# Bias rows by identity products, the row maximum beside the root, and a new order in the FFN passage of a six-stage decoder

### What does this kernel compute?

```python
def _L0_xattn_ref(query, key, value, ...):
    ...
    out = out @ Wo.T + bo
    return out

def _L0_ffn_ref(x, w1, conv_w, conv_b, w2):     # 128 -> 512 -> 128
    def act_quant(x):
        scale = 127.0 / jnp.clip(jnp.max(jnp.abs(x), axis=-1, keepdims=True), 1e-05)
        return jnp.clip(jnp.round(x * scale), -128, 127) / scale
    def weight_quant(w):
        scale = 1.0 / jnp.clip(jnp.mean(jnp.abs(w)), 1e-05)
        return jnp.clip(jnp.round(w * scale), -1, 1) / scale
    def bit_linear(x, w):
        return jnp.einsum('bsd,hd->bsh', act_quant(x), weight_quant(w))
    h = bit_linear(x, w1)
    h = depthwise_conv1d(h.transpose(0, 2, 1), conv_w, conv_b)   # 3 taps along the sequence
    h = jax.nn.silu(h.transpose(0, 2, 1))
    return bit_linear(h, w2)

x = _layernorm(x + _L0_attn_ref(x, ...))
x = _layernorm(x + _L0_xattn_ref(x, ctx, ctx, ...))
x = _layernorm(x + _L0_ffn_ref(x, ...))
x = _layernorm(x + _L1_attn_ref(x, ...))
x = _layernorm(x + _L1_xattn_ref(x, ctx, ...))   # k, v = (layer_norm(ctx) @ Wkv), 16 heads share them
x = _layernorm(x + _L1_ffn_ref(x, ...))
return x
```

### What does the change do?

Six things are changed in one diff:

- The bias `bo1` of the cross attention's output is no longer added by DVE; PE puts it down by a product of the identity with the row's copies on all partitions, ahead of the projection. The row `cb` under the taps is put down in the same manner, no longer by one row of ones.
- In `quantised`, DVE subtracts the mean and takes the row maximum of the absolute values before it waits for the root; it scales the maximum and the rows by the root afterwards.
- PE's program transposes tile 0's hidden values before the wide keys' product and tile 1's behind it, and computes the wide values behind the second FFN product.
- ACT copies the transposed hidden values ahead of the wide keys.
- DVE takes the low part of the wide keys (`wide_keys`) after the first `low_parts2` of the next stage. PE waits for it before it writes bank 7 anew.
- Fillers: 18 ahead of tile 1's turn (8 before), 24 ahead of the hidden values' transposition (none before), 8 at the head of the next stage (20 before).

```diff
--- before.py
+++ after.py
@@ -89,7 +89,7 @@
 
 FILL = {
     'start': 10, ('qkv', 1): 1, ('stacks', 0): 28, ('stacks', 1): 1, (0, 0, 0): 49, (0, 0, 1): 8, (0, 0, 5): 8,
-    ('ffn', 1): 8, ('window', 0): 20, ('window', 4): 11, ('to_wide', 0): 8, ('to_wide', 1): 4, ('to_wide', 2): 34,
+    ('ffn', 1): 18, ('ffn', 2): 24, ('window', 0): 8, ('window', 4): 11, ('to_wide', 0): 8, ('to_wide', 1): 4, ('to_wide', 2): 34,
     'norm': 34,
 }
 AT_00 = (0, 2, 3, 4)
@@ -526,11 +526,14 @@
             def out_project(L, t):
 
                 o, w_ = bank(t, P, P), weight(("o0", "o1", "o2")[L])
+                if L == 1:
+                    pe.wait_ge(sig["rows_in1"], 16)
+                    mm(o, ident[:], row("bo1"), start=True, stop=False)
                 if L == 2:
                     pe.wait_ge(sig["remg"], 1)
                     mm(o, REMG[:, tile(t)], w_, start=True, stop=False)
                 pe.wait_ge(sig["zT"], 2 * L + t + 1)
-                mm(o, ZT[:, tile(t)], w_, start=L < 2, stop=True).then_inc(sig["o_ps"], 1)
+                mm(o, ZT[:, tile(t)], w_, start=L == 0, stop=True).then_inc(sig["o_ps"], 1)
 
             def x_transpose(t, ready, n):
                 transpose_tile(X, t, "xT_ps", ready, t + 1)
@@ -558,7 +561,7 @@
             def hidden_bias(t):
 
                 pe.wait_ge(sig["max"], LAYER)
-                mm(bank(2 + t), ones[0:1, :], row("cb")[0:1, :], start=True, stop=False)
+                mm(bank(2 + t), ident[:], row("cb"), start=True, stop=False)
 
             def hidden_tap(t, k):
 
@@ -639,24 +642,28 @@
             for k in range(NK):
                 ins = tr(bank(6, k * P, P), CN[:, k, :], ident[:])
             ins.then_inc(*single("cnT"))
-            pe.wait_ge(sig["cnT"], 1)
-            pe.wait_ge(sig["w_in3"], 16)
-            mm(bank(7), weight("xk"), CNT[:], start=True, stop=True).then_inc(*single("xk"))
-            for k in range(NK):
-                ins = mm(bank(6, k * XD, XD), CNT[:, k * P:k * P + P], weight("xv"), start=True, stop=True)
-            ins.then_inc(*single("xv"))
-            for t in range(NT):
-                keep_warm(("hq", t), 4 + t)
+            def turn_hidden(t):
+
                 pe.wait_ge(sig["hq" if t else "hq_act"], 1)
                 for c in range(FFC):
                     ins = tr(bank(4 + t).bitcast(BF16)[:, c * P:c * P + P], HQ[:, t, c * P:c * P + P], identb[:])
                 ins.then_inc(sig["hT_ps"], 1)
+
+            keep_warm(("ffn", 2))
+            turn_hidden(0)
+            pe.wait_ge(sig["cnT"], 1)
+            pe.wait_ge(sig["w_in3"], 16)
+            mm(bank(7), weight("xk"), CNT[:], start=True, stop=True).then_inc(*single("xk"))
+            turn_hidden(1)
             pe.wait_ge(sig["w2q"], 1)
             for t in range(NT):
                 pe.wait_ge(sig["hT"], t + 1)
                 for c in range(FFC):
                     ins = mm(bank(t, 0, P), HT[:, t, c * P:c * P + P], W2Q[:, c, :], start=c == 0, stop=c == FFC - 1)
                 ins.then_inc(sig["f_ps"], 1)
+            for k in range(NK):
+                ins = mm(bank(6, k * XD, XD), CNT[:, k * P:k * P + P], weight("xv"), start=True, stop=True)
+            ins.then_inc(*single("xv"))
 
 
             def queries_keys2(t):
@@ -670,6 +677,8 @@
                 pe.wait_ge(sig["qc"], 2 + t + 1)
                 pe.wait_ge(sig["xkv"], 1)
                 stack(t, QUERIES, t).then_inc(sig["q_ps"], 1)
+                if t:
+                    pe.wait_ge(sig["xkl"], 1)
                 stack(6 + t, KEYS_, t).then_inc(sig["k_ps"], 1)
 
             def values2(t):
@@ -1035,12 +1044,12 @@
             f(HQ[:, 0, :], U[:, 0, :], ACT.Identity, bias=RNDS[:, 1:2]).then_inc(*did("hq_act"))
             act.wait_ge(sig["single_ps"], SINGLE_PS["cnT"])
             f(CNT[:], bank(6), ACT.Identity, scale=column(2), bias=column(3)).then_inc(*did("cnT"))
+            for t in range(NT):
+                act.wait_ge(sig["hT_ps"], t + 1)
+                f(HT[:, t, :], bank(4 + t).bitcast(BF16)[:, 0:512], ACT.Copy).then_inc(*did("hT"))
             act.wait_ge(sig["single_ps"], SINGLE_PS["xk"])
             f(KHL[0:64, :], PS[0:64, 7, :], ACT.Copy).then_inc(*did())
             f(KHX[64:128, :], PS[64:128, 7, :], ACT.Copy).then_inc(*did("khi"))
-            for t in range(NT):
-                act.wait_ge(sig["hT_ps"], t + 1)
-                f(HT[:, t, :], bank(4 + t).bitcast(BF16)[:, 0:512], ACT.Copy).then_inc(*did("hT"))
 
 
             def high_parts2(t):
@@ -1352,10 +1361,6 @@
                 else:
                     v.tensor_tensor(Y[:, t, :], ps, X[:, t, :], ALU.add).then_inc(*did())
                 settle()
-                if L == 1:
-                    dve.wait_ge(sig["rows_in1"], 16)
-                    v.tensor_tensor(Y[:, t, :], Y[:, t, :], row("bo1"), ALU.add).then_inc(*did())
-                    settle()
                 norms[L, t] = norm_stats(Y, (t,), again=L == 2)
 
             def head_stacks(L, t, src):
@@ -1572,11 +1577,9 @@
                 weighed(1, t)
                 v.tensor_tensor(ZT[:, tile(t)], bank(6 + t, 0, P), REC[:, tile(t)], ALU.mult).then_inc(*did("zT"))
 
-            def scales(t, least, back, name=None):
+            def scales(t, back, name=None):
 
                 col = [sm(c + t, 1) for c in (AMAX, INV, SCALE)]
-                v.tensor_scalar(col[0], col[0], least, None, ALU.max).then_inc(*did())
-                settle()
                 v.reciprocal(col[1], col[0]).then_inc(*did())
                 back()
                 settle()
@@ -1585,10 +1588,15 @@
 
             def quantised(t):
 
-                norm_apply(X, Y, (t,), norms[1, t], "x2")
+                v.tensor_scalar(X[:, t, :], Y[:, t, :], sm(MV + 2 * t, 1), None, ALU.subtract).then_inc(*did())
+                settle()
                 v.tensor_reduce(sm(AMAX + t, 1), X[:, t, :], AX.X, ALU.max, apply_absolute_value=True).then_inc(*did())
-                settle()
-                scales(t, 1e-5, lambda: v.tensor_scalar(sm(DESCALE + t, 1), sm(AMAX + t, 1), 1.0 / 127.0, None, ALU.mult).then_inc(*did()))
+                dve.wait_ge(sig["rstd"], norms[1, t])
+                settle()
+                v.tensor_scalar(sm(AMAX + t, 1), sm(AMAX + t, 1), sm(RSTD + t, 1), 1e-5, ALU.mult, ALU.max).then_inc(*did())
+                v.tensor_scalar(X[:, t, :], X[:, t, :], sm(RSTD + t, 1), None, ALU.mult).then_inc(*did())
+                settle()
+                scales(t, lambda: v.tensor_scalar(sm(DESCALE + t, 1), sm(AMAX + t, 1), 1.0 / 127.0, None, ALU.mult).then_inc(*did()))
                 v.tensor_scalar(Y[:, t, :], X[:, t, :], sm(SCALE + t, 1), ROUND, ALU.mult, ALU.add).then_inc(*did())
                 settle()
                 v.tensor_scalar(Y[:, t, :], Y[:, t, :], -ROUND, sm(DESCALE + t, 1), ALU.add, ALU.mult).then_inc(*did("xs"))
@@ -1626,7 +1634,9 @@
                 settle()
                 v.tensor_reduce(sm(AMAX + t, 1), U[:, t, :], AX.X, ALU.max, apply_absolute_value=True).then_inc(*did())
                 settle()
-                scales(t, 2e-5, lambda: v.tensor_scalar(sm(DESCALE + t, 1), sm(AMAX + t, 1), 0.5 / 127.0, wcl[:, 1:2], ALU.mult,
+                v.tensor_scalar(sm(AMAX + t, 1), sm(AMAX + t, 1), 2e-5, None, ALU.max).then_inc(*did())
+                settle()
+                scales(t, lambda: v.tensor_scalar(sm(DESCALE + t, 1), sm(AMAX + t, 1), 0.5 / 127.0, wcl[:, 1:2], ALU.mult,
                                                         ALU.mult).then_inc(*did()), None if t else "hscale")
                 if t == 0:
                     continue
@@ -1638,14 +1648,13 @@
 
                 dve.wait_ge(sig["khi"], 1)
                 dve.wait_ge(sig["wide_set"], 1)
-                v.tensor_tensor(KHL[64:128, :], PS[64:128, 7, :], KHX[64:128, :], ALU.subtract).then_inc(*did())
+                v.tensor_tensor(KHL[64:128, :], PS[64:128, 7, :], KHX[64:128, :], ALU.subtract).then_inc(*did("xkl"))
 
             def wide_values():
                 dve.wait_ge(sig["single_ps"], SINGLE_PS["xv"])
                 vps = bank(6, 0, NK * XD).rearrange("p (k d) -> p k d", k=NK)
                 v.tensor_copy(VX[:], vps).then_inc(*did("xkv"))
 
-            wide_keys()
             for t in range(NT):
                 dve.wait_ge(sig["f_ps"], t + 1)
                 v.scalar_tensor_tensor(out=Y[:, t, :], in0=bank(t, 0, P), scalar=sm(DESCALE + t, 1), in1=X[:, t, :],
@@ -1732,6 +1741,7 @@
                 return [lambda: third_out(t), lambda: residual(2, t), lambda: second_norm(t)]
 
             low_parts2(0)
+            wide_keys()
             keys2(0)
             values2(0)
             for step in lead(2, 0):
```

### What does the profiler show before the change?

One profiled execution on the slowest core, in us unless ns is written; L12 is line 12 of the kernel. 1 busy time (PEld: TensorE's weight loads), 2 busy tenths in 40 slices (PEclk: granted clock), 3 DMA queues, 4 the chain that ended last, 5 costly groups with the idle time before them and its releaser, 6 DMA issues.

```text
span 225.6 us, 4340 instructions; the slowest of 8 cores (222.8 to 225.6 us)
## 1 busy us (share of the span) xinstructions
PE 186.4 (83%) x1700; PEld 122.0 (54%) x1700; DVE 146.8 (65%) x368; ACT 84.6 (37%) x169; POOL 84.4 (37%) x110
## 2 busy tenths in 40 slices
PE   5569778788989557989887856999999998799992
PEld 3359454445624344653646612444445566688892
DVE  7489547648677566847254666888889747472263
ACT  3023674334501631332512157677676530010000
POOL 8954535798200010000001104877887780100001
PEclk9956999999996999999758988999999999999999
DMA  5999980000000000000000000000000000000000
GB/s 111 265 222 350 335 281 32 0 3 4 3 0 0 1 0 3 0 3 0 0 0 6 0 0 0 3 0 1 0 4 0 0 3 0 0 3 0 0 3 23
DMA packets 2036, 9.37 MB, mean 42 GB/s; under 512 B 224, under 2 KB 864, under 8 KB 1760
## 3 DMA queue, kind: packets, MB, share of 16 engines
q1 hardware_dynamic: 2016, 9.09, 14.0%
HBM read 8.96 MB, written 0.13 MB: 40 GB/s over the span
## 4 chain that ended last, share of the span: by engine, by line
PE 56%; DVE 24%; ACT 7%; issue 4%; DMA 3%; POOL 3%; SPq 1%; POOLq 0%; DVEq 0%; ACTq 0%
PE PS L906 6%; PE PS L794 6%; PE PS L486 4%; DMA R<-in_rows 3%; PE PS L784 3%; DVE NMP L1399 3%; DVE NMW L1773 3%; PE PS L785 2%; PE PS L567 2%; PE PS L921 2%; PE PS L414 2%; PE PS L460 2%; PE PS L810 2%; PE PS L766 2%; PE PS L430 2%
## 5 line engine op out<-in xcount | busy, mean ns | idle before, releaser
L1178 POOL TENSOR_TENSOR SM<-SM,powm 128x1 f32<-128x1 f32 (+2 forms) x12 | 7.3, 609 | 60.6 <-DVE SM L1335 60.6
L1773 DVE TENSOR_REDUCE NMW<-PS 128x1 f16<-128x512 f32 x32 | 20.7, 686 | 6.8 <-PE PS L766 6.2
L949 ACT ACTIVATE AREA<-PS,LN_LIFT 128x512 f32<-128x512 f32 (+1 forms) x24 | 14.9, 631 | 23.5 <-PE PS L464 17.5
L1119 ACT ACTIVATE AREA<-PS,LN_LIFT 128x512 f32<-128x512 f32 x32 | 20.3, 684 | 7.6 <-PE PS L785 4.6
L1302 POOL TENSOR_TENSOR VP<-VP,AREA 128x512 f32<-128x512 f32 x16 | 20.3, 1269 | 6.7 <-ACT AREA L1119 6.0
L414 PE MATMUL PS<-identb 128*128 128x128 bf16 x224 | 18.9, 252 | 2.7 <-POOL identb L1163 2.1
L414 PEld LDWEIGHTS PS<-identb 128*128 128x128 bf16 x224 | 17.2, 116 | 4.3 <-POOL identb L1163 2.1
L1399 DVE TENSOR_REDUCE NMP<-PS 128x4 f16<-128x512 f32 (+2 forms) x24 | 14.2, 626 | 7.4 <-PE PS L431 7.1
L1177 POOL TENSOR_TENSOR SM<-SM,powm 128x1 f32<-128x1 f32 x2 | 1.1, 548 | 43.6 <-DVE SM L1335 43.6
L1779 DVE RECIPROCAL V<-PS 128x256 f32<-128x256 f32 x8 | 14.0, 1756 | 2.9 <-PE PS L803 2.6
L794 PE MATMUL PS<-AREA,VX 128*64 128x256 f32 x128 | 15.6, 385 | 0.0
(11 more groups left out here) (302 smaller groups left out, 409.3 us busy)
## 6 DMA issues: line engine op xcount, KB each, us to landing
W<-in_w SPq DMA_DIRECT2D x1, 3460.0 KB, 28.3
W<-in_w SPq DMA_DIRECT2D x1, 1888.0 KB, 18.4
AREA<-in_convrows SPq DMA_DIRECT2D x1, 768.0 KB, 13.0
AREA<-in_w SPq DMA_DIRECT2D x1, 512.0 KB, 9.3
R<-in_rows SPq DMA_DIRECT2D x1, 512.0 KB, 11.2
W<-in_w SPq DMA_DIRECT2D x1, 416.0 KB, 13.8
W<-in_w SPq DMA_DIRECT2D x1, 259.0 KB, 8.5
W<-in_w SPq DMA_DIRECT2D x1, 256.0 KB, 3.0
```

The source lines that it names most:

```text
L949: f(PN[:, n % RING, 0:HG * nq], bank(4 + n % 2, 0, HG * nq), func, scale=scale, bias=bias).then_inc(*did("p"))
L1119: f(PX[:, c % 2, kt, :], bank(3 + (NK * c + kt) % 2), ACT.Exp, scale=float(XD) ** -0.5, bias=LN_LIFT[:]).then_inc(*did("px"))
L1773: v.tensor_reduce(NMW[:, c, m:m + 1], bank(1 + n % 2 if n else 3), AX.X, ALU.max, negate=True).then_inc(*did("xmax"))
```

### What were the times without the change?

| | |
|---|---|
| time, median of 3 runs | 227.56 us (227.41 to 228.22) |
| time of the profiled execution | 227.36 us |
| its span on the slowest core (core 3) | 225.6 us (the eight cores: 222.8 to 225.6) |
| mean granted TensorE clock, by core | 0.939 (core 3) to 0.962 |
| PE busy | 186.4 us (83% of the span) |
| DVE busy | 146.8 us (65%) |
| ACT busy | 84.6 us (37%) |
| POOL busy | 84.4 us (37%) |
| chain that ended last | PE 56%, DVE 24%, ACT 7%, issue 4%, DMA 3%, POOL 3% |

### Faster or slower?

Run time went down by 1.6%.

The changed kernel took 224.1 us (223.57 to 224.9) against 227.49 us before (227.1 to 228.22), 4 runs each. The ratio is 0.984, 95% interval 0.9804 to 0.9875, or about 3.4 us faster. The span of the slowest core fell from 225.6 to 222.3 us, and the median of the eight cores from 224.1 to 221.1 us.

The account below looks back on a forecast made before the run. No engine is full; one chain of short steps from PE to DVE, POOL and ACT bounds the passage. Front 0.3 and back 1.7 us give 225.5, the clock's 0.3 gives 225.2 us, range 223.8 to 226.9.

Parts of the forecast that it names:

- Front of the passage: Before the taps: bias addition leaves DVE's chain, mean subtraction and row maximum run beside POOL's root; tile 1 ready 0.7 us earlier.
- PE has the identity product done while it waits: Ahead of the projection: the bias product on PE costs nothing, while 0.30 us of bias addition leaves DVE's chain.
- PE is not ready: Ahead of tile 1's transposition: 18 fillers end near 67.4 us, so it begins only about 0.3 us earlier.
- Back of the passage: Behind the taps: tile 0's hidden values are copied earlier, its second product starts near 78.0 instead of 79.71, 1.7 us.
- the moved wide keys and wide values would cost nothing: In front of the next stage: wide keys' low part and wide values fall into gaps of DVE and PE, no cost.
- whatever leaves the chain moves everything behind it: Whole passage: one chain of short steps sets the pace, so the 2.0 us saved all count towards the kernel's time.
- The clock: On the eight tap pieces, 5.41 us against about 3.8 undisturbed: the fall may pass in part, counted as 0.3 us.
- The rival: Fall moves onto 24 fillers and transposition, 1.4 us becomes 2.8, another fall follows, 228.9 us; slower by over 0.5%: 0.05.

### Why was the prediction right in its direction and its range, and short by a third?

The forecast was 225.2 us, range 223.8 to 226.9, 80% for faster; 224.1 us was measured. Of the forecast gain of 2.4 us against the measured 3.4, the parts stand as follows.

**The main cause.** The passage from the cross attention's last reciprocal to the next stage's first maxima product went from 26.35 us on the slowest core (median 26.60) to 22.15, some 4.2 us less. 1.70 us of it is TensorE's clock: the granted clock no longer falls to 0.50 on the tap products (5.40 us before, 3.70 after). 2.5 us is a shorter chain at full clock, since one core that ran the old chain without a fall took 24.66 us. This second part is the new order (1.82 us) and the front of the passage (0.67 us). On the slowest core 0.55 us was lost ahead of the passage and 0.3 us behind it (137.48 and 137.81 us), which leaves the 3.3 us by which its span fell. By medians of the cores the rest behind the passage grew by 1.0 us, by means by 0.3. Order and fillers are needed together: with the old order in the changed kernel it took 227.43 us, and with the old fillers (8 ahead of tile 1's turn, none ahead of the hidden values' transposition, 20 at the head of the next stage) 227.12 us. The front was not taken out by itself.

**Front of the passage: tile 1 quantised 0.7 us earlier. Right.** It was ready 5.04 us behind the reciprocal in place of 5.81.

**"PE has the identity product done while it waits." Right for tile 1, wrong for tile 0, and put at nothing.** Tile 0's bias product stands among attention products, where PE does not wait. The next product came 0.22 us later by it, and the passage began 0.26 us later between cores that had been level.

**"PE is not ready: the 18 fillers leave 0.3 us of the 0.7." Wrong in size.** 0.67 us reached the chain. I took PE's time ahead of the fillers as unchanged, but the identity products get out of the way 0.29 us sooner than the one-row products: with one-row biases in the changed kernel the same copy came at 5.86 us, with identity products at 5.56, before at 6.23. And the 10 extra fillers held PE only 0.10 us too long: with 8 it came at 5.46.

**Back of the passage: 1.7 us from the new order. Right for the passage.** The second product came 1.82 us sooner behind the taps, and 1.8 again when the order alone was changed in the kernel before. That the moved wide keys and wide values would cost nothing came true (8.45 us behind the second product in both kernels), but only with the fillers at the head of the next stage cut from 20 to 8: with all 20 this stretch took 8.68 us. What I had not seen is that this gain does not reach the end by itself: with the new order alone the kernel took 227.26 us, ratio 0.998, and the whole change with the old order took 227.43 us, ratio 1.000. The step "whatever leaves the chain moves everything behind it" holds only while the clock does the same.

**The clock: 0.3 us counted. Mis-sized; it was 1.70 us in the passage.** I expected the fall to pass in part. It passed altogether on seven of eight cores, where before every core had one. The runs point at two gaps of TensorE. The faster front closed most of the one ahead of the taps: with the old fillers in the changed kernel the taps took 3.70 us on every core, while PE's idle time ahead of tile 1's turn was 0.24 us on core 5 and had been 0.71 on core 3 of the kernel before. With the new order and the old fillers but the old front, the taps had the fall on four of eight cores. Which half of the front did it, the bias products or the quantisation, was not run. The 24 fillers fill the gap behind the taps: with the old fillers PE idled 1.71 us there on core 5, the clock fell on five of eight cores, and the kernel took 227.12 us. The 18 fillers ahead of tile 1's turn did neither; with 8 in their place and the 24 kept, two runs gave 223.09 and 224.09 us. Put into the kernel before, they moved the fall from the taps (on six cores before, one now) to the wide keys behind them, and the kernel took 229.11 us.

The Trainium skill, "TensorE: Matmul & The Clock Gate", section "What's actually happening", says that "the default state is throttled, and activity releases the throttle", at 1.2 and 2.4 GHz. The traces agree: only 0.50 and 1.00 of full clock were granted in this passage, and in it the falls came behind TensorE's gaps of 0.71 to 2.37 us. By the section "Terms" of the same page of the Trainium skill a microsecond at half clock costs half of one. The tap pieces agree (1.70 us for a fall of 3.4 us). For the rest of the kernel the measurement decides: over the 64 cores of the eight kernels the rest took 132.6 us plus 0.37 us for each microsecond at half clock, a fitted line that leaves 0.15 us unexplained (standard deviation).

**The rival: the fall moves onto the 24 fillers, 228.9 us. It did not come.** One core of eight fell, at 79.3 us, behind the second product, and its passage took 22.97 us. A fall behind the taps is a real danger all the same: the change with the old fillers lost nearly its whole gain to one (227.12 us).

**Missing from the sum: what later stages give back.** The rest went from 136.83 to 137.83 us (medians), with 13.7 us at half clock in place of 10.7. With the new order alone it was 139.18 us and 17.3 us. By the line above, 6.6 us more of half clock is about 2.4 us, and the rest grew by 2.3. All six experiments had more half clock there than the kernel before, also the one whose passage was longer. The work there is the same in all these kernels, and what the rest takes goes with where the falls land, whatever the kernel. On the 18 cores, of six kernels, where the first fall came 19.22 to 19.79 us behind the passage, the rest took 139.0 to 139.2 us: seven of the eight cores with the new order alone, one of the change, none before. On the eight cores, of six kernels, where it came 27.0 to 27.3 us behind, it took 136.6 to 136.7 us: two before, one of the change. Why the end of the passage stands so on nearly all cores of one kernel stays open.

### What carries over to other kernels?

An edit in one stage can change where TensorE's clock falls in others (10.7 us at half clock behind the passage before, 13.7 to 17.3 in the seven other kernels), so read the granted clock of every core from the changed place to the end, before crediting or blaming the edit. In this kernel fillers belonged in the gap that was left once the real work had moved, and only there: 24 in that gap, with 12 fewer behind it, took the kernel from 227.12 us to 223.09 and 224.09; 10 in a gap that was no longer the weak one cost 0.1 us of the passage, and the same 10 in the kernel before made it 0.7% slower. A product that leaves one engine's chain is free only where the engine that takes it waits: the bias product was free for tile 1 and cost 0.22 us for tile 0. With eight cores the slowest sets the time, so a fall on five of them (227.12 us) cost nearly as much as one on all (227.43 us).

### What did the runs show that I had not expected?

- A fall comes or stays away on different cores of one execution of one program. With the old fillers five of eight cores fell, with passages of 22.3 us against 24.8. The Trainium skill, "TensorE: Matmul & The Clock Gate", section "What's actually happening", says that the window in which the chip watches TensorE's activity is free-running and does not reset when the kernel starts, which fits it; no run here tests that by itself.
- Time at half clock predicts the length of the 137 us behind the passage to 0.15 us, whatever was done in the passage: 135.1 us with 6.9 to 7.0 us of it (three cores of two kernels), 138.9 to 139.2 us with 17.1 to 17.5. The eight cores of the change alone run from 135.06 to 139.01 us.
- Putting a bias down by a 128-row identity product was quicker for the products around it than by a one-row product, 0.29 us over the taps and the bias, though the profile gives the two bias pieces of 128 x 512 nearly the same length (1.02 and 1.12 us).
